# A third PSUM bank for attention scores, and softmax exponents transposed and normalised by one TensorE product

**Profile.** The page is one execution under the profiler, slowest core; times in us unless marked ns, Lnnn a source line. Parts: engine busy times, 40 slices in busy tenths (PEclk is TensorE's granted clock), DMA queues, the critical chain, the costliest instruction groups (busy, mean ns, idle before and its releaser), DMA issues.

```text
span 1011.8 us, 18583 instructions
## 1 busy us (share of the span) xinstructions
PE 720.4 (71%) x5753; PEld 560.9 (55%) x5753; DVE 687.9 (68%) x1936; ACT 617.1 (61%) x1584; POOL 600.8 (59%) x814
## 2 busy tenths in 40 slices
PE   2557666677788768776787788768787786877642
PEld 1335454446566645554666566647666574766641
DVE  2644887777778778775888788878787882463232
ACT  3756976977688658775887588778575571100000
POOL 4635563965476448785755388678665593452615
PEclk9979987988899889775999899989998997989895
DMA  2981201322233123211354344334453354877641
GB/s 74 237 209 48 48 27 46 123 68 75 73 103 95 64 76 106 76 53 42 116 145 120 92 136 145 119 93 145 141 148 102 108 153 128 259 226 228 203 136 35
DMA packets 86066, 116.85 MB, mean 115 GB/s; under 512 B 10404, under 2 KB 66127, under 8 KB 85967
## 3 DMA queue, kind: packets, MB, share of 16 engines
q1 hardware_dynamic: 81870, 107.26, 36.8%
q0 software_dynamic: 4096, 8.40, 2.7%
HBM read 92.99 MB, written 26.82 MB: 118 GB/s over the span
## 4 chain that ended last, share of the span: by engine, by line
PE 29%; DVE 21%; issue 17%; ACT 12%; POOL 10%; DMA 6%; SPq 5%; POOLq 0%; ACTq 0%; DVEq 0%; PEldq 0%
ACT ering L772 6%; DVE modt L825 5%; PE tbank L1059 5%; PE misc L1072 5%; DVE nmax L998 5%; PE dnbank L1113 4%; ACT tring L720 3%; PE upbank L1103 3%; PE misc L1020 3%; PE sbank L1128 3%; POOL ering L570 3%; POOL og L646 3%; PE misc L1027 2%; DMA o_scratch<-osl 2%; DVE mid L975 2%
## 5 line engine op out<-in xcount | busy, mean ns | idle before, releaser
L570 POOL TENSOR_TENSOR ering<-ering,rden 128x512 f32<-128x512 f32 (+3 forms) x512 | 357.0, 721 | 264.1 <-DVE rden L813 262.2
L772 ACT ACTIVATE ering<-sbank,nmax 128x512 f32<-128x512 f32 (+3 forms) x512 | 269.0, 529 | 101.4 <-DVE nmax L998 96.9
L720 ACT ACTIVATE tring<-tbank,hb,hs 128x512 f32<-128x512 f32 (+1 forms) x384 | 264.7, 712 | 62.9 <-PE tbank L1059 59.1
L825 DVE SCALAR_TENSOR_TENSOR modt<-tring,ha,tbank 128x512 f32<-128x512 f32 (+1 forms) x384 | 249.5, 650 | 77.2 <-ACT tring L720 76.1
L998 DVE TENSOR_REDUCE nmax<-sbank 128x1 f32<-128x512 f32 (+3 forms) x512 | 236.6, 483 | 69.3 <-PE sbank L1130 68.0
L1128 PE MATMUL sbank<-kstack,qstack 128*128 128x512 bf16 (+3 forms) x512 | 152.4, 325 | 148.3 <-ACT ering L772 121.1
L1059 PE MATMUL tbank<-ident,ering 128*128 128x128 f32 x1280 | 215.5, 294 | 7.5 <-POOL ering L570 7.5
L1059 PEld LDWEIGHTS tbank<-ident,ering 128*128 128x128 f32 x1280 | 156.6, 153 | 29.6 <-POOL ering L570 10.7
L1128 PEld LDWEIGHTS sbank<-kstack,qstack 128*128 128x128 bf16 x512 | 52.6, 103 | 203.2 <-ACT ering L772 141.8
L772 ACT ACTIVATION_READ_ACCUMULATOR ering<-sbank,nmax 128x1 f32 x512 | 105.6, 206 | 0.0
L1130 PE MATMUL sbank<-causal,identb 128*128 128x128 bf16 x512 | 104.8, 231 | 0.0
(11 more groups left out here) (152 smaller groups left out, 820.5 us busy)
## 6 DMA issues: line engine op xcount, KB each, us to landing
wr<-w_scratch SPq DMA_DIRECT2D x99, 578.0 KB, 4.1
qstack<-q_scratch SPq DMA_DIRECT2D x192, 32.0 KB
xg<-x_scratch SPq DMA_DIRECT2D x21, 256.0 KB, 3.1
o_scratch<-osl SPq DMA_DIRECT2D x21, 256.0 KB, 4.7
q_scratch<-qpart SPq DMA_DIRECT2D x24, 128.0 KB, 3.0
k_scratch<-kpart SPq DMA_DIRECT2D x24, 128.0 KB, 2.6
kstack<-k_scratch SPq DMA_DIRECT2D x32, 96.0 KB
x_scratch<-osb SPq DMA_DIRECT2D x2, 1472.0 KB, 11.2
```

The lines of the kernel that those rows point to most:

```text
L570: g.tensor_tensor(e, e, rden[:, h % ERING, i:i + 1].to_broadcast([P, w]), ALU.mult).then_inc(s_prob, 1)
L720: a.activation(tring[:, n % TRING, 0:w], tbank[:, c, 0:w], ACT.Tanh, bias=hb[:, h % H:h % H + 1], scale=hs[:, h % H:h % H + 1]).then_inc(s ...
L772: a.activation(ering[:, h % ERING, P_OFF[q]:P_OFF[q] + w], sbank[:, (CHUNKS * h + Q_BANK[i]) % 2, Q_COL[i]:Q_COL[i] + w], ACT.Exp, bias=nm ...
L825: v.scalar_tensor_tensor(modt[:, mod_place(h), CHUNK_OFF[c]:CHUNK_OFF[c] + w], tring[:, n % TRING, 0:w], ha[:, h % H:h % H + 1], tbank[:, ...
```

**Timings so far.**

| | before |
|---|---|
| time, median of 3 runs | 1012.24 us (1011.65 to 1018.33) |
| profiled execution, its own time | 1013.53 us |
| profiled span | 1011.8 us |
| mean granted TensorE clock | 0.902 |
| TensorE busy | 720.4 us (71%) |
| VectorE busy | 687.9 us (68%) |
| ScalarE busy | 617.1 us (61%) |
| GpSimd busy | 600.8 us (59%) |

**Task.**

```python
# q, k, v: (8, 16, 512, 8), float32
att = jnp.einsum('bhqd,bhkd->bhqk', q, k) * (1.0 / math.sqrt(hd))
att = jnp.where(causal[None, None, :, :], att, -jnp.inf)
probs = jax.nn.softmax(att, axis=-1)
fire = jax.nn.sigmoid(st * (probs - thr))
lif_w = fire + lk * (1.0 - fire)
mod = probs * lif_w
mod = mod / (jnp.sum(mod, axis=-1, keepdims=True) + 1e-08)
y = jnp.einsum('bhqk,bhkd->bhqd', mod, v)
# x = layernorm(x + proj(y)); per token, two of 8 experts (128 -> 512 -> 128, relu),
# weighted sum, out projection; x = layernorm(x + that)
```

**Modification.** The scores get three banks (one for query block 3, one for blocks 2 and 0, one for block 1), so that a score matmul waits only for exponents of the head before. GpSimd no longer multiplies the exponents; it makes, for each head, four 128x128 unit matrices scaled by the reciprocal sums, in two operations, in a ring of two heads. TensorE multiplies each block of exponents (as the stationary operand) by the scaled unit matrix, which transposes and divides it at once, in place of the transpose instruction. The ring of exponents goes from 4 heads to 3. The third score bank is taken from the experts: until the heads' end the up and down products of a tile share one bank, so that up of a tile waits for the last add of the tile before it; after the heads three pairs of banks take turns, where there were two.

```diff
--- before.py
+++ after.py
@@ -25,10 +25,10 @@
 
 Q_ORDER, Q_BANK, Q_COL = [3, 2, 0, 1], [0, 1, 1, 2], [0, 0, 384, 0]
 STEP_TILES = [[0], [1, 2], [3], []]
-BEFORE_IN_BANK = [-1, 0, 0, 1]
+BEFORE_IN_BANK = [-3, -1, -1, 0]
 SHARERS = [1, 3, 3, 4]
 
-ERING, TRING, MRING = 4, 3, 6
+ERING, TRING, MRING, DRING = 3, 3, 6, 2
 SRING = 2 * GROUP
 SCALE = float(np.float32(1.0 / np.sqrt(HD)))
 LN_EPS = 1e-5
@@ -79,7 +79,7 @@
 U = [MOE_FIRST[g] + int(MOE_EVERY[g] * i) for g in range(NS) for i in range(TILES[g])]
 QUAD_TILES = [[TILE0[g] + i for i in range(4 * q, min(4 * q + 4, TILES[g]))] for g in range(NS) for q in range(QUADS[g])]
 
-FREE_BANKS = min(k for k, at in enumerate(U) if at >= B * STEPS + 12)
+FREE_BANKS = min(k for k, at in enumerate(U) if at >= B * STEPS + 4)
 QUAD_SET = [g for g in range(NS) for q in range(QUADS[g])]
 TILE_SET = [g for g in range(NS) for i in range(TILES[g])]
 TILE_QUAD = {k: q for q, ks in enumerate(QUAD_TILES) for k in ks}
@@ -233,6 +233,7 @@
         den = sb("den", [P, ERING, NT])
         rden = sb("rden", [P, ERING, NT])
         ering = sb("ering", [P, ERING, HEAD_COLS])
+        scaled = sb("scaled", [P, DRING, NT, P])
         tring = sb("tring", [P, TRING, 512])
         modt = sb("modt", [P, MRING, HEAD_COLS])
         yraw = sb("yraw", [P, T])
@@ -287,10 +288,9 @@
         z = sb("z", [P, NT, C])
         osb = sb("osb", [P, NT, C])
 
-        sbank = ps("sbank", [P, 2, 512])
+        sbank = ps("sbank", [P, CHUNKS, 512])
         tbank = ps("tbank", [P, CHUNKS, 512])
         upbank = ps("upbank", [P, 512])
-        dnbank = ps("dnbank", [P, 512])
         misc = ps("misc", [P, 512])
 
         qk_dram = [nc.dram_tensor(f"{n}_scratch", (B, 3, HD, H, T), BF16).ap() for n in "qk"]
@@ -328,7 +328,7 @@
         s_max = sem("s_max")
         s_exp = sem("s_exp")
         s_rden = sem("s_rden")
-        s_prob = sem("s_prob")
+        s_scaled = sem("s_scaled")
         s_trans = sem("s_trans")
         s_tanh = sem("s_tanh")
         s_mod = sem("s_mod")
@@ -382,9 +382,11 @@
         def tile_banks(k):
 
             if k < FREE_BANKS:
-                return upbank, dnbank, 1
-            back = 2 if k >= FREE_BANKS + 2 else 1
-            return (tbank[:, 0, :], tbank[:, 1, :], back) if k % 2 else (upbank, dnbank, back)
+                return upbank, upbank, k - 1
+            pairs = [(sbank[:, 0, :], sbank[:, 1, :]), (upbank, sbank[:, 2, :]), (tbank[:, 0, :], tbank[:, 1, :])]
+            turn = (k - FREE_BANKS) % len(pairs)
+            last = k - len(pairs) if k - len(pairs) >= FREE_BANKS else FREE_BANKS - 1 if turn == 1 else -1
+            return pairs[turn][0], pairs[turn][1], last
 
         block = ctx.enter_context(nc.Block())
 
@@ -561,13 +563,14 @@
                 pool.wait_ge(s_p2, 2 * b + n + 1)
                 g.tensor_tensor(parts[n][2][:, :], q32[n][:, :], parts[n][1][:, :], ALU.subtract).then_inc(s_p3, 1)
 
-            def normalise(h, i):
-
-                q = Q_ORDER[i]
-                w = P * (q + 1)
-                pool.wait_ge(s_rden, 2 * h + i // 2 + 1)
-                e = ering[:, h % ERING, P_OFF[q]:P_OFF[q] + w]
-                g.tensor_tensor(e, e, rden[:, h % ERING, i:i + 1].to_broadcast([P, w]), ALU.mult).then_inc(s_prob, 1)
+            def scaled_unit(h, half):
+
+                there = slice(2 * half, 2 * half + 2)
+                pool.wait_ge(s_rden, 2 * h + half + 1)
+                if h >= DRING:
+                    pool.wait_ge(s_trans, CHUNKS * (h - DRING + 1))
+                g.tensor_tensor(scaled[:, h % DRING, there, :], ident[:, :].unsqueeze(1).to_broadcast([P, 2, P]),
+                                rden[:, h % ERING, there].unsqueeze(2).to_broadcast([P, 2, P]), ALU.mult).then_inc(s_scaled, 1)
 
             split_rest(0, 0)
             split_rest(0, 1)
@@ -577,11 +580,9 @@
             for s in range(END):
                 h, sub = divmod(s, NT)
                 if sub == 0 and 0 < h <= B * H:
-                    normalise(h - 1, 2)
-                    normalise(h - 1, 3)
+                    scaled_unit(h - 1, 1)
                 if sub == 2 and h < B * H:
-                    normalise(h, 0)
-                    normalise(h, 1)
+                    scaled_unit(h, 0)
                 b = batch_at(s, 8)
                 if b is not None:
                     pool.wait_ge(s_vst, b + 1)
@@ -770,7 +771,7 @@
 
                         act.wait_ge(s_trans, CHUNKS * (h - ERING + 1))
                     a.activation(ering[:, h % ERING, P_OFF[q]:P_OFF[q] + w],
-                                 sbank[:, (CHUNKS * h + Q_BANK[i]) % 2, Q_COL[i]:Q_COL[i] + w], ACT.Exp,
+                                 sbank[:, Q_BANK[i], Q_COL[i]:Q_COL[i] + w], ACT.Exp,
                                  bias=nmax[:, h % ERING, i:i + 1],
                                  accum_out=den[:, h % ERING, i:i + 1]).then_inc(s_exp, 1)
 
@@ -996,7 +997,7 @@
                     w = P * (Q_ORDER[i] + 1)
                     dve.wait_ge(s_scores, NT * h + SHARERS[i])
                     v.tensor_reduce(nmax[:, h % ERING, i:i + 1],
-                                    sbank[:, (CHUNKS * h + Q_BANK[i]) % 2, Q_COL[i]:Q_COL[i] + w], AX.X,
+                                    sbank[:, Q_BANK[i], Q_COL[i]:Q_COL[i] + w], AX.X,
                                     ALU.max, negate=True).then_inc(s_max, 1)
                 if sub == 2 and h < B * H:
                     reciprocal_den(h, 0)
@@ -1052,12 +1053,13 @@
 
                 n = CHUNKS * h + c
                 if c == 0:
-                    pe.wait_ge(s_prob, NT * (h + 1))
+                    pe.wait_ge(s_scaled, 2 * (h + 1))
                 if n >= CHUNKS:
                     pe.wait_ge(s_mod, n - CHUNKS + 1)
                 for j, (k, q) in enumerate(CHUNK_BLOCKS[c]):
-                    ins = t.transpose(tbank[:, c, P * j:P * (j + 1)],
-                                      ering[:, h % ERING, P_OFF[q] + P * k:P_OFF[q] + P * (k + 1)], ident[:, :])
+                    ins = t.matmul(tbank[:, c, P * j:P * (j + 1)],
+                                   ering[:, h % ERING, P_OFF[q] + P * k:P_OFF[q] + P * (k + 1)],
+                                   scaled[:, h % DRING, Q_ORDER.index(q), :], start=True, stop=True)
                 ins.then_inc(s_trans, 1)
 
             def weigh_values(gg):
@@ -1094,10 +1096,12 @@
                 pe.wait_ge(s_wl[k % WRING], 16 * (k // WRING + 1))
                 if i == 0:
                     pe.wait_ge(misc_emptied, USE["xg", q])
-                bank, _, back = tile_banks(k)
-                if k >= back:
-                    pe.wait_ge(s_mid, k - back + 1)
+                bank, _, last = tile_banks(k)
+                if last >= 0:
+                    pe.wait_ge(s_osl, last + 1)
                 if k >= FREE_BANKS:
+                    pe.wait_ge(s_exp, NT * B * H)
+                if k >= FREE_BANKS + 2:
                     pe.wait_ge(s_mod, CHUNKS * B * H)
                 for c in range(NC):
                     ins = t.matmul(bank[:, P * c:P * (c + 1)], wr[:, k % WRING, W_UP + P * c:W_UP + P * (c + 1)],
@@ -1106,9 +1110,7 @@
 
             def down(k):
                 pe.wait_ge(s_mid, k + 1)
-                _, bank, back = tile_banks(k)
-                if k >= back:
-                    pe.wait_ge(s_osl, k - back + 1)
+                bank = tile_banks(k)[1]
                 for c in range(NC):
                     ins = t.matmul(bank[:, 0:C], mid[:, k % MIDRING, c, :],
                                    wr[:, k % WRING, W_DOWN + C * c:W_DOWN + C * (c + 1)], start=(c == 0), stop=(c == NC - 1))
@@ -1124,7 +1126,7 @@
                     if Q_COL[i] == 0 and BEFORE_IN_BANK[i] + NT * h > 0:
 
                         pe.wait_ge(s_exp, BEFORE_IN_BANK[i] + NT * h)
-                    bank = sbank[:, (CHUNKS * h + Q_BANK[i]) % 2, Q_COL[i]:Q_COL[i] + w]
+                    bank = sbank[:, Q_BANK[i], Q_COL[i]:Q_COL[i] + w]
                     t.matmul(bank, stack[0][:, h % SRING, P * q:P * (q + 1)], stack[1][:, h % SRING, 0:w],
                              start=True, stop=False)
                     t.matmul(bank[:, P * q:w], identb[:, :], causal[:, :], start=False, stop=True).then_inc(s_scores, 1)
```

**After the run.** Change in run time: -0.62%.

| | before | after |
|---|---|---|
| time, median of 20 runs | 1012.78 us | 1006.68 us (1003.24 to 1013.68) |
| ratio to before | | 0.9938, 95% interval 0.9918 to 0.9957 |
| profiled span | 1011.8 us | 1004.8 us |
| mean granted TensorE clock | 0.902 | 0.948 |

A forecast was written before the change was run, and what follows sets the result against it. Prediction: TensorE is held by latency, mainly waits on exponents. Waits removed (-121) and work added (+146) give +25; clock -30, gaps -15, shared bank +15, third pair -5 sum to -10, near 1002 us, range 968 to 1040.

The forecast's parts named there:

- A float32 product takes two instructions where a transpose takes one, 146 us more work: TensorE's 1280 exponent blocks: 282 ns a product against 168 ns a transpose, adding 146 us of work.
- TensorE would become the limit where tiles are dense: Densest stretch: 26 us more on 98.4 busy gives TensorE 124 us of work in 120.
- The third bank takes away the waits on exponents, 121 us: Ahead of score matmuls: TensorE's idle time until exponents leave a bank goes, worth up to about 121 us.
- GpSimd's relief buys little by itself: GpSimd's multiplications, 357.0 us, make TensorE wait only 7.5 us, so removing them alone buys little.
- A fuller TensorE holds its clock, worth about -30: Head phase: about half of an 8% shorter transpose time, on some 745 us of work, is -30 us.
- One bank for up and down costs 15 us: Expert tiles while heads run: a shared bank ties TensorE closer to VectorE, +15 us.
- The third pair of banks behind the heads gives 5 us: After the heads: a third pair of tile banks, -5 us.
- the part that fills gaps -15: TensorE's remaining gaps, partly filled because scores run ahead: estimated at -15 us.

The follow-up runs named there:

- the relief alone: Kernel before, two score banks, plain transposes; GpSimd makes only scaled units, waited for but unused, division left out, ring of three: 988.53 us, ratio 0.976.
- the kernel with one transpose: Changed kernel with each product put back to a plain transpose; scaled units made and waited for, division left out: 971.45 us, ratio 0.9583.

**Why the prediction was right, and where its terms were wrong.**

The prediction was a little faster, near 1002 us, and the kernel took 1006.68, a ratio of 0.9938 (0.9918 to 0.9957) where it had 0.990. Faster by over 1% had been called the likeliest outcome (0.46); what was measured lies in the band within 1%, which had 0.18. The time came out through terms that missed in opposite directions, which was luck. The six measured times of the two choices side by side (us; the kernel before is the median of 1012.55 or 1014.18 measured beside the others):

| | two score banks | three score banks |
|---|---|---|
| multiplications on GpSimd, one transpose | 1013 to 1014 | 998.5 |
| scaled units on GpSimd, one transpose (division left out) | 988.5 | 971.5 |
| scaled units on GpSimd, float32 product (two instructions) | 1041.3 | 1006.7 |

Main cause of the outcome: the changes of the banks (-14 us) and GpSimd's relief (-27 us, down the right column) are worth 41 us together, and the second TensorE instruction for each of the 1280 blocks takes 35 of them back. That leaves -6, which is what was measured.

1. *A float32 product takes two instructions where a transpose takes one, 146 us more work.* Right: the group went from 215.5 to 365.4 us, 149.9 more. The net price is 35 us with three banks and 53 with two, since the rest falls into time in which TensorE stood idle: span less busy time was 291 us before and is 186 after, or some 158 if the 71 score matmuls missing from the trace after are added at the 395 ns mean of their kind, an estimate. That TensorE would become the limit where tiles are dense (124 us of work in 120) came true in direction: from 520 to 640 us it was busy 111.1, with 184 blocks passed where there had been 200.

2. *The third bank takes away the waits on exponents, 121 us.* The wait went (121.1 us before, 8.6 with the banks alone), the time did not follow: the banks alone gave 14 us. This is the largest miss: the prediction put the whole of a wait into its sum as if nothing stood behind it. With the banks alone TensorE waited 44.1 us for GpSimd's multiplications, where it had waited 7.5, and 26.9 for VectorE before down products, where it had waited 9.8. The same bank changes were worth 14 us to the kernel before, in which TensorE was busy 71% of the span, 17 with the relief alone (988.5 to 971.5; 72%) and 35 with the product (1041.3 to 1006.7; 79%). That a bank is worth more the fuller TensorE is, is read from these three pairs and not tested further.

3. *GpSimd's relief buys little by itself, as TensorE waits only 7.5 us for it.* Wrong: a term put at nothing. Relieved alone, with two banks, the kernel was 24 us faster (ratio 0.976). The 7.5 us is what TensorE's own rows put down to GpSimd. A delayed transpose can delay ScalarE's tanh and what follows it round the loop, and end as some other wait; that it does so here is an argument, not shown step by step. In the chain of waits before, the multiplications stood with 3.4% of 760 us = 26 us, which is the size of the gain. With three banks they stood with 7.7%, 58 us, and the relief gave 27, so the chain told that the term was not nothing, and told its size in one case of two. A small part is the two engines' meeting at SBUF: a VectorE operation of 342 ns median, which reads two operands from SBUF, took up to 2194 ns beside the multiplications and 745 without them, and the long ones end 0.14 to 0.16 us behind a GpSimd operation. The operations of this form were busy 7.3 us less with the relief, and TensorE's wait for them fell from 13.6 to 6.6 us, so this is some 7 of the 24 us, an estimate from these rows. The Trainium skill, page "SBUF — State Buffer", section "SBUF: two separate sides", says that VectorE and GpSimd take a shared port pair as an exclusive lock for a whole instruction, also where a VectorE operation has two SBUF inputs and the GpSimd operation reads SBUF; the times at which the long operations end agree with it. The granted clock rose a little too, from a mean of 0.895 over the runs before to 0.908. How the rest divides was not measured.

4. *A fuller TensorE holds its clock, worth about -30.* The direction is shown: the mean granted clock over all runs of a kernel was 0.895 to 0.897 before, 0.898 with the banks alone, 0.908 with GpSimd's relief and one transpose, with two banks and with three, but 0.947 with the product and three banks, 0.956 with the product and two, and 0.940 with each transpose issued twice. From 460 to 480 us, the stretch with the lowest grant before, it was 0.54 there, so mostly the lower of the two levels (1.2 of 2.4 GHz), with TensorE busy 12.7 us of these 20 and 15.3 of the 20 ahead; in the changed kernel it was 0.83, with TensorE busy 17.0 us of the 20 and 14.4 of the 20 ahead. The size: from the kernel with one transpose to the changed one, the four groups that do the same work in both (causal product, up, down, values) went from 101.7 + 85.6 + 72.2 + 76.2 = 335.7 us to 97.8 + 82.7 + 68.8 + 76.5 = 325.8, or 3% less. On the 745 us of the prediction that would be 22, an estimate from these rows; it is already inside the 35 us net. The Trainium skill, page "TensorE: Matmul & The Clock Gate", section "Part 4: PE-mode transpose", says that an instruction in transpose mode does not count towards the clock like other work; it says so beside its measurements of a bf16 transpose. The measurement decides against it for the float32 transposes here: with nothing but transposes added, the clock rose from 0.908 to 0.940, most of the way to the 0.947 with products.

5. *One bank for up and down costs 15 us.* Not there: made alone on the kernel before, it gave 1.0015 (0.9983 to 1.0046), so at most 5 us. The add of the tile before comes one step earlier in program order, and TensorE seldom has to wait for it: 1.8 us in all in the changed kernel.

6. *The third pair of banks behind the heads gives 5 us.* From the last modulate operation to the end were 165.7 us before (1011.8 - 846.1) and are 162.5 after (1004.8 - 842.3), 3 less; but with GpSimd's relief alone, which has two pairs, it was 163.1 (986.0 - 822.9), and with the banks alone, which have three, 164.0 (993.2 - 829.2). So little or nothing of it comes from the pairs.

Set side by side in the groups that were measured, the banks (waits -121, shared bank +15, third pair -5) were put at -111 us and gave -14, which is 97 less; the product (work +146, clock -30, the part that fills gaps -15) was put at +101 and cost 35, 66 too much; the relief was put at nothing and gave -27. The misses of +97, -66 and -27 cancel to +4, and so a sum of -10 met a measured -6. The steps that failed are that a removed wait is a gain of the same size, and that a price is nearly the work it adds; the mechanism behind both, engines that wait for each other in turn, was not in the sum.

**What to carry to other kernels.**

In a loop of engines at 70 to 80% each, neither a wait nor a piece of work is worth its full length: removing 121 us of one wait gave 14 us, adding 146 us of work to the fullest engine cost 35. Read what an engine is worth from the chain of waits as well as from who waits directly for it, and take neither for the price: GpSimd's multiplications had 7.5 us of direct waits and 26 us of the chain, and their relief gave 24; with three banks they had 44.1 and 58 us, and it gave 27. The way to the price was to make each part of the change alone. A float32 product that merges a transpose with a division moves work from an engine with room to the one with least; the relief was worth more than the third bank, and a way to have it with one instruction a block instead of two would be worth up to 35 us.

**What the runs showed of the hardware.**

- A float32 transpose of 128x128 is one instruction, a float32 product of the same shape two: 215.5 us for 1280 blocks against 365.4.
- The loads of the exponents as the stationary operand take longer for a product than for a transpose: 192 against 141 ns median.
- Transposes alone raise the granted clock: with each issued twice, its mean over the runs went from 0.908 to 0.940.
- VectorE operations with two operands in SBUF stretch beside GpSimd operations, until 0.14 to 0.16 us behind the end of these: 342 ns median, up to 2194 beside multiplications of up to 1067 ns; beside GpSimd operations of 612 ns and half as many, up to 745.
